# A transformer tower on one core: a new order at the start of the second attention, and the last batch's feed-forward block in two halves

**Trace summary.** The page is one execution under the profiler, slowest core; times in us unless marked ns, Lnnn a source line. Parts: engine busy times, 40 slices in busy tenths (PEclk is TensorE's granted clock), DMA queues, the critical chain, the costliest instruction groups (busy, mean ns, idle before and its releaser), DMA issues.

```text
span 2548.6 us, 47052 instructions
## 1 busy us (share of the span) xinstructions
PE 1986.8 (78%) x11274; PEld 1233.3 (48%) x11274; DVE 2315.3 (91%) x8692; ACT 1752.7 (69%) x3557; POOL 1927.9 (76%) x3018
## 2 busy tenths in 40 slices
PE   4773757778788888888888878887878888888885
PEld 2221325555555555555555555554555555555553
DVE  4663969999999999999999999999999999999993
ACT  2442437777777777777777777777777777877774
POOL 6631437888888888888888787888887888888883
PEclk8886969999999999999999999999999999999997
DMA  1000100000000000000000000000000000000000
GB/s 36 15 4 14 20 5 3 3 11 3 13 2 12 2 12 2 12 2 10 2 12 2 8 6 2 12 2 12 2 12 2 12 2 12 2 12 2 11 1 13
DMA packets 35760, 20.89 MB, mean 8 GB/s; under 512 B 21461, under 2 KB 32347, under 8 KB 35707
## 3 DMA queue, kind: packets, MB, share of 16 engines
q1 hardware_dynamic: 32118, 17.44, 2.9%
q0 software_dynamic: 2048, 2.10, 0.4%
q10 hardware_dynamic: 1541, 0.75, 0.1%
HBM read 13.91 MB, written 2.10 MB: 6 GB/s over the span
## 4 chain that ended last, share of the span: by engine, by line
DVE 62%; issue 11%; POOL 8%; ACT 2%; PE 2%; DVEq 1%; POOLq 0%; ACTq 0%
DVE c_largest L1570 17%; DVE c_left L1568 15%; DVE c_left_lesser L1560 7%; DVE c_greater L1531 7%; DVE c_greater L1558 6%; DVE c_greater L1562 6%; DVE c_largest L1572 6%; POOL c_masked L1492 2%; POOL c_lesser L1411 2%; POOL c_scores L1397 1%; POOL c_shift L1485 1%; POOL c_rstd L1462 1%; PE c_ps_s L1072 1%; POOL c_h L1449 0%; POOL c_both L1403 0%
## 5 line engine op out<-in xcount | busy, mean ns | idle before, releaser
L1091 PE MATMUL c_ps_o<-c_expT,c_vals 128*33 128x128 f32 x5120 | 663.4, 277 | 343.6 <-ACT c_expT L1275 341.3
L1091 PEld LDWEIGHTS c_ps_o<-c_expT,c_vals 128*33 128x33 f32 x5120 | 523.3, 112 | 586.7 <-ACT c_expT L1275 568.0
L1492 POOL TENSOR_TENSOR c_masked<-c_scores,c_masked 128x516 f32<-128x516 f32 x512 | 655.1, 1280 | 105.5 <-ACT c_masked L1265 99.1
L1265 ACT ACTIVATE c_masked<-c_scores,c_shift 128x516 f32<-128x516 f32 x512 | 371.2, 725 | 414.2 <-POOL c_shift L1485 411.2
L1072 PE MATMUL c_ps_s<-c_kT,c_qT 128*128 128x512 f32 x1024 | 549.0, 619 | 13.5 <-ACT c_kT L1237 13.5
L1568 DVE MATCH_REPLACE8 c_left<-c_largest,c_left 128x274 f32<-128x274 f32 x1024 | 434.3, 424 | 0.0
L1570 DVE MAX8 c_largest<-c_left 128x8 f32<-128x274 f32 x1024 | 433.5, 423 | 0.0
L1411 POOL TENSOR_TENSOR c_lesser<-c_both,c_greater 128x258 int32<-128x258 int32 x512 | 374.9, 732 | 54.1 <-DVE c_greater L1531 2.4
L1270 ACT ACTIVATE c_masked<-c_masked,c_shift 128x516 f32<-128x516 f32 x512 | 370.6, 724 | 59.9 <-POOL c_masked L1492 57.9
L1403 POOL TENSOR_TENSOR c_both<-c_scores 128x258 int32<-128x258 int32 x512 | 343.5, 671 | 42.6
L1275 ACT ACTIVATE c_expT<-c_ps_t 128x640 f32<-128x640 f32 x512 | 356.7, 697 | 12.2 <-PE c_ps_t L1081 11.7
(11 more groups left out here) (189 smaller groups left out, 2618.9 us busy)
## 6 DMA issues: line engine op xcount, KB each, us to landing
c_w_routed<-in_w_routed SPq DMA_DIRECT2D x64, 129.0 KB, 2.0
c_x_in<-normedT SPq DMA_DIRECT2D x32, 128.0 KB, 2.3
c_vals<-mem_v SPq DMA_DIRECT2D x128, 0.5 KB
out<-c_result SPq DMA_DIRECT2D x16, 128.0 KB, 2.0
e_w<-in_w_b SPq DMA_DIRECT2D x32, 32.5 KB, 1.8
hidden<-in_table,token_ids POOLq DMA_INDIRECT x64, 2.5
e_w<-in_L_ffn_W SPq DMA_DIRECT2D x32, 32.0 KB, 2.0
e_b<-in_b SPq DMA_DIRECT2D x32, 0.2 KB, 2.2
```

The source lines that it names most:

```text
L1091: last = nc.tensor.matmul(ps_o[0:HV, j * P:(j + 1) * P], vals[u][:, c, :], expT[j % 2][:, c, :], start=(c == 0), stop=(c == T))
L1265: nc.scalar.activation(masked[j % 2][:, :], scores[u][:, j, :], ACT.Relu, scale=-STEEP, bias=shift[:, j, 1:2]).then_inc(dropped, 1)
L1492: nc.gpsimd.tensor_tensor(masked[j % 2][:, :], scores[u][:, j, :], masked[j % 2][:, :], ALU.subtract) \
```

**Starting point.**

| what | us |
|---|---|
| median of 3 executions (2551.04 to 2552.72) | 2551.15 |
| the profiled execution, its own time | 2550.34 |
| its span | 2548.6 |
| busy: DVE / PE / POOL / ACT | 2315.3 / 1986.8 / 1927.9 / 1752.7 |
| setup: first DVE work on the loaded weights | 12.60 |
| second attention: first clear, first PE product, first MAX8 | 346.50, 351.95, 366.42 |
| last head: last MAX8 begins | 2501.47 |
| last FFN: last output of the last head copied out begins; last addition (POOL) begins | 2512.11, 2544.60 |

**Computes.**

```python
h = take(W.T, x) * (x != 0)                        # token table
h = h + attn0(layernorm(h))                        # one head, softmax over queries
h = h + experts(layernorm(h))                      # 2 of 8 experts per sequence, gelu, layer norm
# second attention
x = layernorm(h)
q, k, v = split_heads(x @ w_qkv + b_qkv)           # 8 heads
k, v = concat(k, mem_k), concat(v, mem_v)          # 516 keys
s = q @ k.T * hd**-0.5 * scale                     # own key excluded
vk = top_k(s, 32)[..., -1:]                        # the 32nd largest of each row
p = softmax(where(s < vk, -max, s))
h = h + concat_heads(p @ v) @ w_proj + b_proj
# last feed-forward block (FFN)
x = layernorm(h); g = relu(x @ Wi.T + bi)
for l in range(2):                                 # one of 16 routed experts per group of 128 tokens
    g = relu(g @ Ws[l].T + bs[l] + g @ Wr[l, e].T + br[l, e] + g)
out = h + g @ Wo.T + bo
```

**Patch.** The clears of the query buffers, the values and the FFN's input go from the start of the last phase to the start of the experts phase; these buffers now lie in memory that the first attention used before. The row of ones under the input (for the biases) is written in setup, over all 8192 tokens, in the transposed input itself; products of queries and keys read that, and no longer the staged copy. The first batch's key product comes ahead of the query product, which goes to another PSUM bank; ACT copies in a new order, and POOL forms the first two lists between the exclusions and not after all of them. The last batch's FFN is written anew: tokens in two halves, one for ACT and one for DVE, with products that give tokens on partitions at once, mean and variance by DVE's batch-norm statistics, and biases added beforehand by POOL.

```diff
+        t["qT"] = [t["room"][:, i * S:(i + 1) * S] for i in range(4)]
+        t["xT"] = t["room"][:, 4 * S:5 * S]
+        t["vals"] = [t["room"][:, 5 * S + u * (T + 1) * HV:5 * S + (u + 1) * (T + 1) * HV]
+                     .rearrange("p (c d) -> p c d", c=T + 1) for u in range(2)]
...
+        t["b_rows"] = sb("b_rows", [P, 2, D])
...
+            (t["b_rows"][:, :, :].rearrange("p l d -> p (l d)"), a["b_rows"].partition_broadcast(P)),
...
             nc.vector.memset(t["normedT"][D:P, :], 0.0).then_inc(scaled, 1)
+            dve.wait_ge(scaled, 1)
+            nc.vector.memset(t["normedT"][D:D + 1, :], 1.0).then_inc(ones_set, 1)
+            dve.wait_ge(ones_set, 1)
             dve.wait_ge(loaded, 16 * len(loads))
...
             for v in range(2):
                 nc.vector.memset(w1[v][D:P, :, :], 0.0).then_inc(cleared, 1)
+            for i in range(4):
+                nc.vector.memset(t["qT"][i][:, :], 0.0)
+            nc.vector.memset(t["xT"][D:P, :], 0.0)
+            for u in range(2):
+                nc.vector.memset(t["vals"][u][:, :, :], 0.0).then_inc(vals_cleared, 1)
+            dve.wait_ge(vals_cleared, 2)
+            for u in range(2):
+                nc.vector.memset(t["vals"][u][:, 0:T, HD:HV], 1.0)
+                nc.vector.memset(t["vals"][u][0:M, T, HD:HV], 1.0)
...
-        qT, kT = [sb(f"qT{i}", [P, S]) for i in range(4)], sb("kT", [P, S])
-        vals = sb2("vals", [P, T + 1, HV])
+        qT, kT = t["qT"], sb("kT", [P, S])
+        vals = t["vals"]
...
+        ends = [(ps_s[k], ps_t_both[:, k * S:(k + 1) * S], (ps_o, ps_v)[k]) for k in range(2)]
+        half_cols = [slice(k * 2 * P, (k + 1) * 2 * P) for k in range(2)]
+        half_tiles = [(0, 1), (2, 3)]
...
-                sp.dma_start(x_in[c][0:D, :], t["normedT"][0:D, bass.ds(b * S, S)]).then_inc(staged[c], 16)
+                sp.dma_start(x_in[c][:, :], t["normedT"][0:D + 1, bass.ds(b * S, S)]).then_inc(staged[c], 16)
...
-            store(B - 1)
-            sp.wait_ge(stored, 16 * (B + 1))
+            last = out[B - 1:B, :, :].rearrange("b (j p) d -> p (b j) d", p=P)
+            for k in range(2):
+                sp.wait_ge(half_result, k + 1)
+                sp.dma_start(last[:, 2 * k:2 * k + 2, :], result[:, 2 * k:2 * k + 2, :]).then_inc(stored, 16)
+            sp.wait_ge(stored, 16 * (B + 2))
...
             def project(b, c):
 
-                four = slice(c * 4 * HD, (c + 1) * 4 * HD)
-                pe.wait_ge(staged[c], b * 16 + 16)
+                four, x = slice(c * 4 * HD, (c + 1) * 4 * HD), t["normedT"][0:D + 1, bass.ds(b * S, S)]
                 pe.wait_ge(s_copied, (b * 2 + c) * FOUR - 1 + S_CREDIT)
-                nc.tensor.matmul(ps_s[0][:, :], t["w_q"][:, four], x_in[c][:, :], start=True, stop=True).then_inc(s_ps, 1)
+                nc.tensor.matmul(ps_s[0][:, :], t["w_q"][:, four], x, start=True, stop=True).then_inc(s_ps, 1)
                 pe.wait_ge(s_copied, (b * 2 + c) * FOUR + S_CREDIT)
-                nc.tensor.matmul(ps_s[1][:, :], t["w_k"][:, four], x_in[c][:, :], start=True, stop=True).then_inc(s_ps, 1)
-
-            def project_values(hh):
-
+                nc.tensor.matmul(ps_s[1][:, :], t["w_k"][:, four], x, start=True, stop=True).then_inc(s_ps, 1)
+
+            def project_first():
+
+                four, x = slice(0, 4 * HD), t["normedT"][0:D + 1, 0:S]
+                nc.tensor.matmul(ps_s[1][:, :], t["w_k"][:, four], x, start=True, stop=True).then_inc(s_ps, 1)
+                nc.tensor.matmul(ps_f[:, :], t["w_q"][:, four], x, start=True, stop=True).then_inc(s_ps, 1)
+
+            def project_values(b, hh, first=False):
+
+                x = t["normedT"][0:D + 1, 0:S] if first else x_in[hh // 4]
+                if not first:
+                    pe.wait_ge(staged[hh // 4], b * 16 + 16)
                 two = t["w_vm"][:, hh:hh + 2, :].rearrange("p h c -> p (h c)")
                 for j in range(T):
                     last = nc.tensor.matmul(ps_v[:, OW + j * 2 * VM:OW + (j + 1) * 2 * VM],
-                                            x_in[hh // 4][:, j * P:(j + 1) * P], two, start=True, stop=True)
+                                            x[:, j * P:(j + 1) * P], two, start=True, stop=True)
                 last.then_inc(values_ps, 1)
...
+            def last_ffn():
+                pe.wait_ge(scaled, 2 * B)
+                for k in range(2):
+                    for j in half_tiles[k]:
+                        last = nc.tensor.transpose(ends[k][0][:, j % 2 * P:(j % 2 + 1) * P], attended[:, j, P:2 * P],
+                                                   t["ident"][:, :])
+                    last.then_inc(half_ps[k], 1)
+                pe.wait_ge(aT_sb[0], B)
+                for k in range(2):
+                    pe.wait_ge(half_sb[k], 1)
+                    for j in half_tiles[k]:
+                        for c in range(2):
+                            last = nc.tensor.matmul(ends[k][1][:, j % 2 * D:(j % 2 + 1) * D],
+                                                    attendedT[c][:, j * P:(j + 1) * P], t["w_proj"][:, c, :],
+                                                    start=(c == 0), stop=(c == 1))
+                    last.then_inc(half_ps[k], 1)
+                for k in range(2):
+                    pe.wait_ge(half_normed, k + 1)
+                    for j in half_tiles[k]:
+                        last = nc.tensor.transpose(ends[k][2][0:D, j % 2 * P:(j % 2 + 1) * P], xn[:, j, :], t["ident"][:, :])
+                    last.then_inc(half_ps[k], 1)
+                for k in range(2):
+                    pe.wait_ge(half_sb[k], 2)
+                    nc.tensor.matmul(ends[k][0][:, 0:2 * P], t["w_inT"][:, :], xT[:, half_cols[k]], start=True, stop=True) \
+                        .then_inc(half_ps[k], 1)
+                pe.wait_ge(w_ready, B)
+                for l in range(2):
+                    for k in range(2):
+                        pe.wait_ge(half_sb[k], l + 3)
+                        for j in half_tiles[k]:
+                            last = nc.tensor.matmul(ends[k][l + 1][:, j % 2 * P:(j % 2 + 1) * P], w_routed[:, j, l, 0:HID],
+                                                    g[l][:, j * P:(j + 1) * P], start=True, stop=True)
+                        last.then_inc(half_ps[k], 1)
+                for k in range(2):
+                    pe.wait_ge(half_sb[k], 5)
+                    for j in half_tiles[k]:
+                        last = nc.tensor.matmul(ends[k][0][:, j % 2 * D:(j % 2 + 1) * D], g[2][:, j * P:(j + 1) * P],
+                                                t["w_outT"][:, :], start=True, stop=True)
+                    last.then_inc(half_ps[k], 1)
...
-            pe.wait_ge(made, 1)
             pe.sem_inc(pv_done, O_CREDIT)
-            project(0, 0)
-            project_values(0)
+            project_first()
+            project_values(0, 0, first=True)
             pe.sem_inc(v_ps, 1)
             for j in range(T):
                 score(0, 0, j)
+            pe.wait_ge(made, 2)
             for hh in range(H):
...
-            for at in itertools.product(range(H), range(T)):
-                ffn_step(B - 1, at)
+            last_ffn()
...
+            def last_ffn():
+
+                first, second, third = ends[0]
+                cols = half_cols[0]
+                act.wait_ge(half_ps[0], 1)
+                nc.scalar.activation(attendedT[1][:, cols], first[:, 0:2 * P], ACT.Copy).then_inc(half_sb[0], 1)
+                act.wait_ge(half_ps[0], 3)
+                nc.scalar.activation(xT[0:D, cols], third[0:D, 0:2 * P], ACT.Copy).then_inc(half_sb[0], 1)
+                act.wait_ge(half_ps[0], 4)
+                nc.scalar.activation(g[0][:, cols], first[:, 0:2 * P], ACT.Relu, bias=t["b_in"][:, :]).then_inc(half_sb[0], 1)
+                for l in range(2):
+                    act.wait_ge(half_ps[0], l + 5)
+                    for j in half_tiles[0]:
+                        last = nc.scalar.activation(g[l + 1][:, j * P:(j + 1) * P], (second, third)[l][:, j * P:(j + 1) * P],
+                                                    ACT.Relu, bias=w_routed[:, j, l, HID:HID + 1])
+                    last.then_inc(half_sb[0], 1)
...
-            act.wait_ge(made, 1)
             act.sem_inc(s_copied, S_CREDIT)
-            copy_qk(0, 0)
+            act.wait_ge(s_ps, 1)
+            nc.scalar.activation(kT[:, :], ps_s[1][:, :], ACT.Copy).then_inc(s_copied, 1)
+            act.wait_ge(s_ps, 2)
+            nc.scalar.activation(qT[0][0:HD, :], ps_f[0:HD, :], ACT.Copy).then_inc(s_copied, 1)
             copy_memory(0, 1)
+            copy_scores(0, 0, 0)
             copy_values(0, 0, 0, outputs=False)
-            for j in range(T):
-                copy_scores(0, 0, j)
+            copy_scores(0, 0, 1)
+            for i in range(1, 4):
+                nc.scalar.activation(qT[i][i * HD:(i + 1) * HD, :], ps_f[i * HD:(i + 1) * HD, :], ACT.Copy)
+            copy_scores(0, 0, 2)
+            copy_scores(0, 0, 3)
```

(118 more changed lines are left out.)

**Outcome.** Faster: a run takes 0.72% less time than it did.

| | before | after |
|---|---|---|
| median us (lowest to highest) of 4 executions each | 2551.57 (2551.04 to 2552.72) | 2533.54 (2531.77 to 2534.68) |
| ratio, 95% interval | | 0.9928 [0.9911, 0.9945] |
| the profiled execution, its span | 2550.34, 2548.6 | 2534.68, 2532.9 |

What follows compares the result with a forecast made beforehand. DVE's searches set the pace mid-phase, unchanged; gains lie outside that steady state. End 15.5 plus start 8.5, less setup 4 and moved clears 0.5, gives 19.5 us gained: 2531.5 us expected, range 2527 to 2539.

Steps and rivals of the forecast that it cites:

- steps that vanish: Last batch's FFN: bias copy, transposes and their copies go at projection and output; part of the 15.5 us gain.
- copies that hide under the other half's products: Last batch's FFN in halves: ACT and DVE copies run under the other half's products; part of the 15.5 us gain.
- the products bound the middle part: Last batch's FFN: PE bounds the three wide products, about 2.09 us each.
- The start: Start of the last phase: no clears and an earlier first list bring DVE's first search forward; gain about 8.5 us.
- the clears that are gone: Start of the last phase: PE's first product no longer waits for clears, all moves forward by about 5.3 us.
- the lists that POOL forms earlier: Start of the last phase: POOL forms the first list after two exclusions, not four; about 3 us more gained.
- Setup: Second clear of 8192 columns: DVE reaches the weights at about 16.5 us, not 12.60; a loss of 4 us.
- The clears moved into the experts phase: Start of the experts phase: clears should hide behind its weight loads; at most 1 us lost, 0.5 in the sum.
- The other side: Last phase: run-time addresses delay 32 query and key products by 0.75 us each, eating 24 us; slower had chance 0.02.

**Why the prediction was right.**

**The main cause.** The kernel became faster because the last batch's FFN, which nothing else runs beside, takes 17.0 us in place of 33.2, counted from the copy of the last head's output to the end of the last addition. With the old end put back alone, the otherwise changed kernel took 2549.56 us, 16.0 more, and was no longer measurably faster than the kernel before (2551.84 in the same runs).

**What in the end gave it.** The prediction named two things, steps that vanish and copies that hide under the other half's products, and set a gain of 15.5 us for the whole; the traces show 16.2. Both hold, in about equal parts: with the new steps, all copies on ScalarE and no step of one half under a step of the other the stretch took 24.9 us; with the overlap back it took 15.75, and 17.0 in the changed kernel, where VectorE shares the copies. Some of the overlap's part is a higher clock of TensorE: over the stretch the granted clock was 0.51 without overlap, 0.67 and 0.60 with it, and PE was busy for 13.99, 11.10 and 12.68 us with the same instructions. By parts of the two traces, the inversion, scaling and transposes gave 1.7 us, the projection up to the sum 2.3, the normalisation 3.8, and from the transposes of the normalised rows to the last addition 8.4. The projection's products themselves cost the same (3.69 and 3.66 us); what went is what followed them. That the products bound the middle part was right: PE was busy in 4.00 of the 4 us from 2524 to 2528. That VectorE shares the copies made no difference that the executions show: with ScalarE alone on them the kernel took 2533.51 us, against 2533.54, with a spread of 5.7 us.

**The start.** Forecast 8.5, measured 8.8 us from the phase's start to the first search (20.1 to 11.3). The forecast had two terms, 5.3 for the clears that are gone and 3 for the lists that POOL forms earlier. The first was right: PE's first product came 0.35 us after the phase's start in place of 5.63. The second gave more: with the lists back in the old order the first search came 15.2 us after the start, so their order gave 3.9. Together that is 9.2, and 8.8 were measured; some of it was lost behind the first exclusion (with the lists in the old order 6.85 us from there to the first search, 6.30 before), where ACT's copies have a new order, though no run shows that this is the cause. The new order of products and copies, for which the forecast had no term, gained nothing that shows: from PE's first product to POOL's first exclusion it took 8.17 us before and 8.12 after.

**Setup.** The step that was mis-sized is the second clear of 8192 columns in setup, the row of ones. The forecast read its price from the first clear's row ("The first took 6.88 us"), and so DVE would reach the weights at 16.5 us. It reached them at 18.29, and the loss was 5.7 us and not 4. A row of 6.88 us is not all that the clear costs: the second clear ended 8.65 us after the first (9.60 to 18.25), and the 1.76 us of idle time ahead of it, shown as issue, belong to it. The four clears of 512 columns at the old start of the last phase took 2.10 us, 0.53 each; sixteen times that, 8.4, would have given the right size. The Trainium skill, "VectorE: DVE Perf Modes", section "Zero memsets can be issued as uint32 (trn2)", says that a memset takes one cycle per element whatever the dtype, and its table gives VectorE 0.96 GHz; 8192 columns are then an estimated 8.5 us, and the traces agree (8.65). That the whole loss was this clear is shown: with it moved to the experts phase the first attention began at 16.47 us, where it had begun at 16.53 before the change.

**The clears moved into the experts phase** cost nothing that shows. The first products there came 14.3 us after the phase's first clear both times (213.79 to 228.09, and 220.97 to 235.25), released by the last load of weights. At most 1 us of loss was forecast, 0.5 in the sum.

**The other side.** Products that read the large buffer at an address computed at run time did not slow the steady state by 24 us, the way in which the prediction saw the change ending slower: from the first to the last search it took 2137.9 us against 2137.4. The products themselves took no longer: the median record of the query products is 594 ns (595 before), of the key products 592 (593 before). The 0.75 us for each product, from which the 24 came, is shown by no run.

**What the forecast had not.** From the first attention's start to the last phase, where nothing was changed but those clears, the trace after takes 1.9 us more; but this stretch took 329.6 to 332.4 us in the five traces with the very same work there (the changed kernel, and the changed kernel with the old end, with ScalarE alone on the copies, without overlap, or with the lists in the old order), and 329.8 in the kernel before; so the 1.9 us are within the spread. The last head took 1.5 us more; the granted clock fell there, which is told below. By the medians the gain was 18.0 us where 19.5 were forecast. That it came so near is in part luck: the forecast's terms measure 16.2 + 8.8 - 5.7 = 19.3 us in the traces, because the setup's error of 1.7 us was made good by smaller errors the other way at the end, at the start and in the experts phase.

**What to carry to other kernels.**

A pipeline that overlaps item n with item n + 1 leaves the last item without a partner: look at that tail as a kernel of its own, split it in halves that overlap, and choose the layout of each product so that no transpose has to follow. Look at the beginning likewise: take clears out of the first product's way, and order the first lists by what the bottleneck engine waits for first. The new order of products and copies gained nothing here that shows. Before a cost is moved off the last phase's path, see what it joins: a clear put on setup's path cost 5.7 us, and the same clear in a wait for weights cost nothing that shows: with it moved there the kernel took 2529.44 us, less than the change as it was made (2533.54).

**What the runs showed of the hardware.**

A large clear shows in the profile with only part of its cost. The 8192-column row reads 6.88 us with 1.66 to 1.76 us of issue time ahead of it in all places where it stood, on 64 partitions and on one; it holds up DVE for about 8.6.

The granted clock of TensorE fell around the last head's last search in all six traces of the changed kernel and its variants, but not in the one trace of the kernel before. Elsewhere in the phase such falls were rare: of 480 stretches of four microseconds between 400 and 2380 us, 10 had a mean under 0.9 in the changed kernel and 12 in the kernel before. The stretches there, of the kernel before and then of the one after (busy PE, PEld, DVE, ACT, POOL; granted clock; DMA):

```profile
2496.00:2500.00 4.00, 2.60 (x23) 2.01 (x23) 4.00 (x16) 2.27 (x4) 1.57 (x3) 1.00 0.00 0
2500.00:2504.00 4.00, 2.48 (x21) 1.88 (x20) 3.86 (x14) 2.72 (x6) 1.79 (x3) 1.00 0.00 0
2504.00:2508.00 4.00, 3.45 (x29) 2.66 (x27) 0.21 (x1) 2.96 (x5) 2.33 (x4) 1.00 0.28 64
```

```profile
2496.00:2500.00 4.00, 2.46 (x22) 1.75 (x21) 4.00 (x17) 2.62 (x5) 1.47 (x2) 1.00 0.00 0
2500.00:2504.00 4.00, 3.21 (x18) 2.19 (x16) 3.83 (x13) 2.92 (x6) 1.94 (x3) 0.57 0.01 2
2504.00:2508.00 4.00, 4.00 (x20) 3.04 (x19) 0.76 (x3) 2.23 (x5) 2.37 (x4) 0.57 0.31 75
```

In the trace after, a group of ten value products took 2.34 us from 2503.15, at a granted clock of 0.50, the lower level (1.2 GHz), where it takes 1.28 at 1.00 (2.4 GHz), and the last head came out 9.80 us after its last search began, against 8.34. In the six traces the last head took 8.9 to 10.5 us. With the row of ones cleared in the experts phase the fall came sooner, 0.63 and 0.52 in the four us ahead of the last search and 1.00 from there on, and it took 9.0. So the 1.5 us look like a cost of the change and not like a chance of one trace, though with a single trace of the kernel before this is not shown. What PE did just before the fall does not tell the traces apart: from 8 to 6 and from 6 to 4 us ahead of the last search it was busy for 1.60 and 0.84 us before the change, and for 1.60 and 0.83 after. Why the clock fell stays open.
